# A two-layer GraphSAGE kernel: the flag is loaded ahead of its test, and the last tile is summed in one set of columns

## The diff under test

TensorE and ScalarE get a new piece "L" in the plan of the first part, which waits for the flag and loads it into a register; it stands where the branch ("J") stood, and the branch now comes two early products later. VectorE, GpSimd and the sync engine load and jump as before. The last of the 25 output tiles is summed with both halves into the same 256 columns (50 products of 256 columns in place of 25 of 512), VectorE has one join fewer for it and normalizes it in one instruction, and its two stores are issued by two engines.

```diff
-                     15: [("J", 0), ("S", 2)], 17: [("S", 3)], 19: [("S", 4)], len(rest) - 1: [("R", 1)]}
+                     15: [("L", 0), ("S", 2)], 17: [("J", 0), ("S", 3)], 19: [("S", 4)], len(rest) - 1: [("R", 1)]}
...
+                a = node_of(s, n)
+                if q == ST - 1:
+                    sp.wait_ge(normed_last, 1)
+                    sp.dma_start(out[a:a + SPRAY, :], y[0:SPRAY, q % TPS, :]).then_inc(out_stored[q % TPS], 16)
+                    break
...
-                V.scalar_tensor_tensor(out=row, in0=b[0:T, D:2 * D], scalar=per_node, in1=row,
-                                       op0=ALU.mult, op1=ALU.add).then_inc(bank_read, 1)
-                dve.wait_ge(bank_read, q + 1)
+                if q < ST - 1:
+                    V.scalar_tensor_tensor(out=row, in0=b[0:T, D:2 * D], scalar=per_node, in1=row,
+                                           op0=ALU.mult, op1=ALU.add).then_inc(bank_read, 1)
+                    dve.wait_ge(bank_read, q + 1)
...
-            factor(ST - 1)
+            n = (ST - 1) % TPS
+            dve.wait_ge(root_inverted, ST)
+            V.tensor_scalar(y[0:T, n, :], y[0:T, n, :], moments[0:T, n, 0:1], deviation[0:T, n, 1:2], ALU.subtract,
+                            ALU.mult).then_inc(normed_last, 1)
...
+                    if what == "L":
+                        act.wait_ge(flag_ready, 1)
+                        slow.append(act.value_load(flag[0:1, 0:1]))
...
             first(BEFORE)
             act.wait_ge(bias_in, 16)
-            act.wait_ge(flag_ready, 1)
-            slow = act.value_load(flag[0:1, 0:1])
-            with act.If(slow > 0):
+            with act.If(slow[0] > 0):
...
+                if q == ST - 1:
+                    break
                 act.wait_ge(factors_ready, q + 1)
...
+            s, n = ORDER[ST - 1]
+            a = node_of(s, n)
+            act.wait_ge(normed_last, 1)
+            act.dma_start(out[a + SPRAY:a + T, :], y[SPRAY:T, (ST - 1) % TPS, :]).then_inc(out_stored[(ST - 1) % TPS], 16)
...
+                    if what == "L":
+                        pe.wait_ge(flag_ready, 1)
+                        slow.append(pe.value_load(flag[0:1, 0:1]))
...
             first(BEFORE)
-            pe.wait_ge(flag_ready, 1)
-            slow = pe.value_load(flag[0:1, 0:1])
-            with pe.If(slow > 0):
+            with pe.If(slow[0] > 0):
...
                 s, n = ORDER[q]
+                if q == ST - 1:
+                    for part in range(2):
+                        ins = mm(bank[q % 8][0:T, 0:D], strip(s)[0:T, t, n * T:(n + 1) * T],
+                                 parts[0:T, t, part * D:(part + 1) * D], t == 0 and part == 0, t == ST - 1 and part == 1)
+                    if t == ST - 1:
+                        ins.then_inc(out_summed, 1)
+                    return
```

More of the change, by code:

```diff
@@ L294, in bass_sage_resnorm @@
         normed = sem("normed")
+        normed_last = sem("normed_last")
         out_stored = [sem(f"out_stored{n}") for n in range(TPS)]
@@ L579, in _ @@
             for q, (s, n) in enumerate(ORDER):
+                a = node_of(s, n)
[3 more added lines that the diff above has]
+                    break
                 sp.wait_ge(normed, q + 1)
-                a = node_of(s, n)
                 sprayed(y[:, q % TPS, :], out[a:a + T, :], out_stored[q % TPS], True)
@@ L1119, in step @@
                         A.copy(z_out[0:T, n % 2, :], bank[ZR[n % 2]][0:T, 0:D]).then_inc(z_copied, 1)
+            slow = []
             def first(plan):
                 for what, n in plan:
-                    if what == "T":
+                    if what == "L":
+                        act.wait_ge(flag_ready, 1)
+                        slow.append(act.value_load(flag[0:1, 0:1]))
+                    elif what == "T":
                         copy_weights(n)
@@ L1380, in _ @@
             pe.wait_ge(ident_ready, 1)
+            slow = []
             def first(plan):
                 for what, n in plan:
-                    if what == "C":
+                    if what == "L":
+                        pe.wait_ge(flag_ready, 1)
+                        slow.append(pe.value_load(flag[0:1, 0:1]))
+                    elif what == "C":
                         count_rows(n)
```

## The computation

```python
def sage_conv(x, edge_index, Wl, bl, Wr):
    src, dst = (edge_index[0], edge_index[1])
    msg = x[src]
    agg = jax.ops.segment_sum(msg, dst, num_segments=N_NODES)
    cnt = jax.ops.segment_sum(jnp.ones((edge_index.shape[1],), x.dtype), dst, num_segments=N_NODES)
    agg = agg / jnp.maximum(cnt, 1.0)[:, None]
    return agg @ Wl.T + bl + x @ Wr.T
h = jax.nn.relu(sage_conv(x, edge_index, W1l, b1l, W1r))
out = sage_conv(h, edge_index, W2l, b2l, W2r)
v = x + out
m, var = mean(v), mean((v - m)**2)          # over the 256 features of a node
result = (v - m) / jnp.sqrt(var + 1e-05)
```

## The kernel as it stood

| | |
|---|---|
| time, median of 3 runs | 533.2 us (532.91 to 533.39) |
| the profiled execution: its time, its span | 532.97 us, 531.1 us |
| TensorE busy | 504.6 us, 95% |
| VectorE, ScalarE, GpSimd busy | 255.0, 167.2, 46.3 us |
| mean granted clock of TensorE | 0.994 of full speed |
| chain of waits: TensorE's share | 86% |
| TensorE's idle time put down to "issue" | 3.4 us in 2 stretches, the longest 3.2 |

### Its profile

How to read it: one execution, slowest core, us unless ns; L and a number is a source line. 1 busy time by engine, 2 the same in 40 slices (tenths; PEclk the granted TensorE clock), 3 DMA queues, 4 the chain that set the end, 5 groups by cost and what they waited for, 6 DMA issues and landing times.

```text
span 531.1 us, 6691 instructions
## 1 busy us (share of the span) xinstructions
PE 504.6 (95%) x2594; PEld 284.7 (54%) x2594; DVE 255.0 (48%) x568; ACT 167.2 (31%) x313; POOL 46.3 (9%) x40
## 2 busy tenths in 40 slices
PE   3988789999999999999999999999999999999995
PEld 2555455445544554555445444545956666666663
DVE  4775767547754865566465334301242254232322
ACT  2346743442343334334423332311133032111111
POOL 5611103001100300030001000100000000000000
PEclk9989999999999999999999999999999999999998
DMA  6590172018141200210030003001549523211111
GB/s 160 101 203 14 45 310 99 1 30 293 44 169 44 72 1 18 62 46 1 23 94 1 0 21 83 16 10 30 137 126 354 216 69 96 60 48 49 49 49 29
DMA packets 23710, 43.44 MB, mean 82 GB/s; under 512 B 3280, under 2 KB 20810, under 8 KB 22907
## 3 DMA queue, kind: packets, MB, share of 16 engines
q1 hardware_dynamic: 21723, 41.53, 26.2%
q0 software_dynamic: 896, 0.90, 0.8%
q10 hardware_dynamic: 1056, 0.53, 0.4%
HBM read 24.85 MB, written 18.10 MB: 81 GB/s over the span
## 4 chain that ended last, share of the span: by engine, by line
PE 86%; DMA 6%; DVE 3%; ACT 2%; issue 1%; SPq 1%; POOL 0%; DVEq 0%
PE bank L1181 85%; DMA counts<-in_L_gnn_W1l 3%; DMA work<-z_rows 1%; DVE work L774 1%; DMA counts<-in_dst,counts 1%; ACT parts L1068 1%; DMA counts<-in_dst 1%; SPq L463 1%; ACT counts L1075 1%; DVE counts L796 1%; DVE parts L781 1%; DMA work<-in_src,chunk_index 0%; ACT counts L1053 0%; PE bank L1205 0%; PE bank L1345 0%
## 5 line engine op out<-in xcount | busy, mean ns | idle before, releaser
L1181 PE MATMUL bank<-counts 128*128 128x500 f32 (+3 forms) x450 | 190.3, 554 | 3.6 <-ACT counts L1061 2.1
L1181 PE MATMUL bank<-counts,parts 125*128 125x500 f16 (+1 forms) x700 | 144.9, 351 | 1.3 <-ACT counts L1075 1.3
L774 DVE TENSOR_TENSOR work<-work 128x1024 f16<-128x1024 f16 (+4 forms) x164 | 106.6, 696 | 70.6 <-PE bank L1181 70.6
L1181 PE MATMUL bank<-parts,counts 125*125 125x512 f16 x625 | 135.5, 379 | 0.8 <-DVE parts L781 0.8
L1075 ACT CAST counts<-bank 128x500 f16<-128x500 f32 (+1 forms) x157 | 89.6, 576 | 126.5 <-PE bank L1181 126.5
L1181 PEld LDWEIGHTS bank<-parts,counts 125*125 125x125 f16 x625 | 85.1, 136 | 50.9 <-DVE parts L781 1.7
L1181 PEld LDWEIGHTS bank<-counts 128*128 128x128 f32 (+1 forms) x450 | 76.2, 190 | 58.1 <-issue 49.6
L1181 PEld LDWEIGHTS bank<-counts,parts 125*128 125x128 f16 x700 | 61.5, 97 | 56.2 <-issue 2.9
L1181 PEld LDWEIGHTS bank<-work 128*128 128x128 f16 x625 | 48.5, 99 | 58.1 <-issue 39.4
L1181 PE MATMUL bank<-work 128*128 128x125 f16 x625 | 61.3, 221 | 4.3 <-issue 3.2
L1006 DVE SCALAR_TENSOR_TENSOR work<-bank,udegree,work 125x256 f32<-125x256 f32 x25 | 12.1, 483 | 77.0 <-PE bank L1181 53.7
(11 more groups left out here) (109 smaller groups left out, 211.7 us busy)
## 6 DMA issues: line engine op xcount, KB each, us to landing
counts_strips<-counts SPq DMA_DIRECT2D x2, 3125.0 KB, 13.8
counts<-counts_strips SPq DMA_DIRECT2D x1, 6250.0 KB, 22.1
z_rows<-counts SPq DMA_DIRECT2D x25, 120.0 KB
work<-z_rows SPq DMA_DIRECT2D x5, 600.0 KB
work<-residual_rows SPq DMA_DIRECT2D x25, 120.0 KB
out_dram<-work SPq DMA_DIRECT2D x25, 120.0 KB
xs<-in_x SPq DMA_DIRECT2D x6, 480.0 KB
residual_rows<-xs SPq DMA_DIRECT2D x5, 480.0 KB
```

Of the source, the lines that this page charges most:

```text
L774: return V.tensor_tensor(hot[:, at % 2, 0:pairs, :, 0:r], each, mine, ALU.is_equal)
L1181: return M.matmul(o, a, b, start=start, stop=stop)
```

## Timing with the edit

The edit hardly moved the run time (-0.3%).

The change took the time from 533.31 us to 532.0 us (medians of 20 runs each); the ratio is 0.997, with a 95% interval of 0.9956 to 0.9983, so 0.9 to 2.3 us. The profiled execution took 531.27 us, its span is 529.4 us.

What follows compares the result with a forecast made beforehand. The prediction took TensorE to bound the kernel (95% busy, 86% of the chain). 533.2 us less 0.7 at the branch and 1.2 in the tail gave 531.3 us, 8 in 10 between 530.0 and 532.6.

Steps and rivals of the forecast that it cites:

- The tail, 1.2 us forecast: After the last product, on the chain in full: one join, the factor with ScalarE's instruction, and one store issue saved, 1.2 us.
- The join that went: In the tail: the last tile's second join, 525.26 to 525.78, goes and gains 0.5 us.
- Normalizing on VectorE: In the tail: one VectorE subtract-and-multiply, estimated at 0.48 us, replaces the factor and ScalarE's 0.60 us, gaining 0.3 us.
- The store: At the end of the tail: the two last stores on two queues save one issue, about 0.35 us.
- The half-wide products: Last tile: 50 half-wide products hold as many columns as the 25 wide ones, so no cost.
- The branch, 0.7 us forecast: At the branch ahead of step 0: splitting load and jump shortens the stop, gaining 0.7 us, anywhere from 0 to 2.
- ScalarE's recovered stop: At the branch: ScalarE gets back part of its 2.96 us stop, shortening TensorE's later 1.34 us wait for it.
- TensorE's early product: Behind the shortened first stop: it needs ScalarE's copy, so TensorE starts again about 1 us sooner, not 2.
- The load taken as 1 us, the jump as 2: At the branch: of TensorE's 3.16 us and ScalarE's 2.96 us stops, about 1 us is load, the remaining 2 us jump.
- the queue hides part of the jump: At the moved jump: it still costs its part, but the queue of two long fp32 products ahead hides some.
- The rival named: stopped twice, 534.3 us: At the branch: load stops both engines as before, jump again for 2 us; about 534.3 us with the tail; slower overall 0.04.

## Review

### Why the prediction was right in its total and wrong at the branch

The gain comes from the tail, after the last product: it went from 6.36 to 5.36 us. It takes 6.3 to 6.4 us in all six profiles with the old tail and 5.4 us in both with the new one. With the tail's change alone the kernel took 531.78 us beside 533.18 us, ratio 0.998 (0.9964 to 0.9996). 531.3 us (530.0 to 532.6) was forecast and 532.0 us measured. The total came within its range although one of its two terms, the gain at the branch, did not show; that the range held says nothing for that term.

*The tail, 1.2 us forecast.* It was on the chain in full and gave 1.0 us. The join that went was 0.5 us, as said. Normalizing on VectorE was to give 0.3 us and gave about 0.4: one instruction of 0.41 us stands where a factor and ScalarE's 0.60 us stood. The store was mis-sized: a second queue was to save the issue of one DMA, 0.35 us, and saved 0.1. The two issues do start together (526.74 and 526.75), but ScalarE's takes 0.54 us, and from the finished tile to the end of the span it is still 2.69 us instead of 2.79. The half-wide products cost 0.06 us (5.45 us from join to join instead of 5.39), near the nothing that was assumed. What the tail still holds: ScalarE normalizes the tile before (0.60 us from 525.29) ahead of the last tile's root (525.79), whose statistics were ready at 525.20. Taking that root first would save about 0.5 us, an estimate from these rows that no run tested.

*The branch, 0.7 us forecast.* This step failed: in the two traces the time from the flag's write to the first step is 19.27 us before and 19.36 us after. The prediction took TensorE as the bound, and ScalarE's recovered stop as a plain gain that would shorten TensorE's wait for it ahead of the first step; that wait is 1.35 us where it was 1.34. In this stretch ScalarE is the busier one: in the six profiles at full clock it works 15.7 to 15.9 of 19.1 to 19.6 us, TensorE 13.4 to 14.2. ScalarE's idle time stayed as it was, 3.55 us before and 3.45 after: the jump stops it for 1.90 us instead of 2.96, but by then it has caught up with TensorE and waits for products. TensorE's single stop of 3.16 us turned into 0.92 + 0.94 us of waits for ScalarE's copies and 1.44 us at the jump. TensorE's early product did start about 1 us sooner, as said, but that won nothing. That TensorE's stop is not the price was shown twice. With load and jump both moved late its stop was 0.65 us, with the branch's change alone it was in one execution nothing; step 0 began 19.60 and 19.14 us behind the flag. That ScalarE's work is the bound instead fits these idle times, but no run made that work shorter.

*The load taken as 1 us, the jump as 2.* Both terms were mis-sized. On TensorE the load has a row of its own: 0.48 us in the kernel before, over at 51.3 us, while TensorE worked on until 52.01. So it is no part of the stop, and loading earlier had nothing to win there: with the load done early and the jump left in its old place TensorE still stopped for 4.49 us, and the kernel took 536.47 us. The jump held TensorE's list for 3.67 us before and 5.06 us after. What differs between the two places is the work queued in front of it: two short transposes, which end 0.7 us behind the jump's start, or, after, an fp32 product that ends 3.8 us behind it. That the queue hides part of the jump was in the prediction, and held.

*The rival named: stopped twice, 534.3 us.* By its own terms the sum is 533.2 + 2 - 1.2 = 534.0 us. It did not come. The load stopped nothing that can be seen, and in its new place TensorE's stop at the jump was under 2 us.

*What stays open.* The branch's change alone was measured twice, at 0.9986 (0.997 to 1.0001) and 0.9997 (0.9966 to 1.0028). A gain of some tenths of a microsecond is not excluded, since the kernel before, measured twice side by side, differed from itself by 1.2 us (534.2 and 533.01). One source of a gain is seen in the traces: where the jump stayed in its old place, two of four profiles show the granted clock at its half level right behind the stop (after stops of 3.01 and 4.49 us; not after 3.16 and 3.27 us), and in the kernel before this cost 1.0 us (20.29 instead of 19.27 us). In the four profiles with the late jump the clock stayed full there. How often the kernel before loses this, eight profiles don't tell.

### What to carry to other kernels

Ahead of the price of a stop, ask which engine is the busiest between the flag and the next point where all must meet; here that was ScalarE, and a shorter stop of TensorE only became a wait for it. Put a jump behind long queued work, not behind short pieces, and don't expect much from an earlier load alone. The tail behind the last product is paid in full: one pass less over the last tile, and one hand-over to another engine less, came back as 0.9 us one for one. Splitting the last store over two queues brought 0.1 us.

### What the runs showed of the hardware

The load and the jump have rows of their own in TensorE's sequencer (duration in ns, three times the same for a single one; start in us). In the kernel before:

```profile
L1413 PEldq TENSOR_LOAD <-flag x1: 484/484/484, 50.8 to 50.8; - x1
L1414 PEldq COMPARE_BRANCH  x1: 3667/3667/3667, 51.3 to 51.3; - x1
```

In the kernel after:

```profile
L1405 PEldq TENSOR_LOAD <-flag x1: 487/487/487, 49.9 to 49.9; - x1
L1435 PEldq COMPARE_BRANCH  x1: 5056/5056/5056, 53.5 to 53.5; - x1
```

Products that were queued ahead of the jump still ran for 0.7 and 3.8 us of this; the rest is the stop, 3.16 and 1.44 us.

The jump goes with a fetch of code. In the kernel before, within 52.3 to 52.5 us, the list of DMA queues shows one packet of the instruction queue, 1.0 us behind the jump's start:

```profile
q8 instruction: 1, 0.02, 38.2%
```

In the kernel after, two such packets start within 54.0 to 54.6 us, while the early products still ran, 2.7 us ahead of the stop:

```profile
q8 instruction: 2, 0.03, 44.2%
```

The share is of 16 engines' time, so a packet took 0.382 x 16 x 0.2 = 1.2 us before and the two took 0.442 x 16 x 0.6 = 4.2 us after, 2.1 each.

The Trainium skill, page "Runtime: NRT & Kernel Launch", section "Instruction fetch mechanics", says that code comes in blocks of 16 KiB by a DMA queue of the engine's own, and that a taken branch to a block that is not at hand holds the engine until the block is there; the packet of 0.02 MB agrees. The Trainium skill, page "Advanced Engine Details and Errata", section "Control Flow Timing", puts a compare-and-branch at about 108 ns. In the trace of the kernel before, the jumps' rows are 0.045 to 0.072 us on the four other engines and 3.67 us on TensorE. ScalarE stood still for 2.96 us all the same: a packet of another instruction queue (q14, 0.01 MB) starts within 55.0 to 55.2 us, about 2 us ahead of its restart at 57.17. What held ScalarE, no row shows outright.

Unexpected was how much the same jump differs from one execution to the next:

| kernel | jump in TensorE's sequencer | q8 packets that start within the same 0.6 us | TensorE's stop |
|---|---|---|---|
| before | 3.67 us | 1 | 3.16 us |
| before, again | 3.52 | 1 | 3.01 |
| tail's change alone | 3.78 | 1 | 3.27 |
| load early, jump in its old place | 4.92 | 2 | 4.49 |
| after | 5.06 | 2 | 1.44 |
| branch's change alone | 5.09 | 2 | 1.48 |
| branch's change alone, again | 3.48 | 1 | none |
| load and jump both late | 3.71 | 1 | 0.65 |

With one packet near its start the jump took 3.5 to 3.8 us in five executions, with two 4.9 to 5.1 us in three. The place of the jump doesn't decide that, and the same kernel shows both; it is also why the stop with load and jump both late was shorter than in the kernel after (a jump of 3.71 us instead of 5.06). That the second packet is the cause is argued from these eight executions; no run set it, and what sends the second packet there stays open.

An idle stretch of TensorE of 3.0 to 4.5 us was followed by the half clock in two cases (3.01 and 4.49 us) and not in two others (3.16 and 3.27 us).
